# GRU on eight cores: reset gate, candidate and old state in a PSUM bank, input share turned once in 16 steps

## Chip, cores and metric

One Trainium2 chip, all 8 cores, two batch rows on each; the cores share nothing and run the same program. The time is that of the slowest core in device microseconds, median over the runs. TensorE multiplies into PSUM (8 banks), VectorE and ScalarE read and write PSUM and SBUF, GpSimd works in SBUF alone, SyncE starts the transfers.

## What is computed

Four layers on x (16 x 128 x 256, float32), each added to x: attention over channels, attention over tokens, a transformer block with 16 heads of 128, and a GRU over the 128 time steps. The change lies in the GRU:

```python
def cell(h, x):
    gi = x @ W_ih + b_ih
    gh = h @ W_hh + b_hh
    i_r, i_z, i_n = jnp.split(gi, 3, axis=-1)
    h_r, h_z, h_n = jnp.split(gh, 3, axis=-1)
    r = jax.nn.sigmoid(i_r + h_r)
    z = jax.nn.sigmoid(i_z + h_z)
    n = jnp.tanh(i_n + r * h_n)
    h_new = (1.0 - z) * n + z * h
    return (h_new, h_new)
```

`D` is 256, so `W_hh` is 256 x 768, and a core carries the states of its two rows through 128 steps, one after the other.

## The kernel before

The program is written out by hand: each engine has its own list of instructions, and semaphores (`wait_ge`, `then_inc`) hold them against one another. The recurrence is the last stage; `gru_set_up` clears its tables during the third layer, the rest follows the last feed-forward product.

**Layout.** The 256 units are cut into `QUADS` = 4 groups of `UNITS` = 64. Products put group j on partitions 32j and 32j + 1 (one for each batch row), 64 columns wide, so four narrow matmuls run side by side in TensorE. That is the row form. A transpose of 32 x 32 blocks on VectorE turns it into the column form, where every partition holds 4 states (`COLS` = 2 batch rows x 2 halves of a unit group). What comes next, a step's few elements, is done in columns; the states that TensorE loads as weights are columns too.

**One step**, with the lines of the instructions:

- TensorE, `gates(t)`: 24 matmuls of 2 weight columns by 64, in the order r, h, z, each 8 (L1664; the trace has two records for each). They wait for the last step's state (`state_s`), those of z also for `ni_turned`. A bank for each gate, in two copies by the parity of t: R 0 and 1, HID 2 and 3, Z 4 and 5; 6 and 7 take the input's blocks (`GI`).
- TensorE, `inject(t + 1)` behind them: the input share of the next step (x W_ih + b_ih) goes into the banks as two matmuls with 128 weight columns, an identity shifted by the step (L1659): 64 columns into R, 128 into Z, the second half of which is the share of the candidate.
- VectorE: the turn of the candidate's input share for the next step (L1759), then the turn of r (L1764), the turn of h (L1766), the first scan (L1769), the turn of z (L1771), the second scan (L1774). Sixteen steps of input share are made at once by `block_share` on TensorE (L1647), spread over steps 1 to 8 of a block, and moved to SBUF with the bias added by `take_block` (L1751) at steps 10 and 11.
- ScalarE: sigmoid of r in columns (L1719), sigmoid of z in rows (L1721), tanh (L1723).

**The scans.** `tensor_tensor_scan` with multiply and add runs state = a x state + b along the free dimension. The first, over `rz` and `thirds`, has three elements for each column: (0, h W_h), (1, bias of h), (r, input share); its third result is i_n + r (h_n + b). The second, over `z3` and a triple of `states`, has (0, n), (-1, h), (z, n): n, then h - n, then z (h - n) + n. ScalarE writes n into the first and third slot of a triple (a broadcast to 4 x 2), the new state lands in the middle slot of the next triple.

**Waits on VectorE and ScalarE.** The first scan waits for the sigmoid of r and the turn of h (`pair_s`), the second for tanh and the turn of z (`nz_s`). All of them are one instruction deep: each waits on the one or two semaphores named here.

Of the kernel before, what the change touches and what calls it, by code (L numbers as in the profile page):

```python
# [1611 lines left out]
class Recurrence:  # L1612


    R, HID, Z, GI = 0, 2, 4, 6
    PARTS = (slice(0, UNITS), slice(UNITS, 3 * UNITS))

    def __init__(self, m, sem):
# [6 lines left out]
        self.npre = w.take(3 * COLS)  # L1625
        self.res = w.take(B * D)
        self.gi = m.gi[:].rearrange("p c (g f) -> p c g f", g=4)
        names = ("cleared first bias block_ps gi injected r_ps h_ps z_ps ni_turned r_turned z_rows n_and_z r_and_hidden npre state "
                 "back_ps copied copied_too stored").split()
        (self.cleared, self.set_s, self.bias_s, self.block_ps, self.gi_s, self.injected, self.r_ps, self.h_ps, self.z_ps, self.ni_turned,  # L1630
         self.r_turned, self.z_rows_s, self.nz_s, self.pair_s, self.npre_s, self.state_s, self.back_ps, self.copied, self.copied_too,
         self.stored) = [sem("gru_" + n) for n in names]
        self.triples = lambda t: self.states[:, STRIDE * (t + 1):STRIDE * (t + 1) + 3 * COLS]
        self.triple = lambda t: self.triples(t).rearrange("p (c s) -> p c s", s=3)
        self.bank = lambda g, t: m.ps[:, g + t % 2, 0:UNITS]


def gru_tensor(nc, pe, m, s, feed):
    w_quads = m.w_hh[:].rearrange("p k (g j f) -> p k j g f", g=3, j=QUADS)
    w_r, w_z, w_h = w_quads[:, :, :, 0], w_quads[:, :, :, 1], w_quads[:, :, :, 2]  # L1640
    w_in = m.w_ih[:].rearrange("p k (g j f) -> p k j g f", g=3, j=QUADS)

# [9 lines left out]

    def inject(t):
# [62 lines left out]
def gru_scalar(nc, act, m, s):  # L1716
    for t in range(N):
        act.wait_ge(s.r_turned, t + 1)
        nc.scalar.activation(s.rz.rearrange("p (c s) -> p c s", s=3)[:, :, 2], s.r_cols[:, 0:COLS], ACT.Sigmoid).then_inc(s.pair_s, 1)  # L1719
# [3 lines left out]
        nc.scalar.activation(s.triple(t)[:, :, 0:3:2], s.npre.rearrange("p (c s) -> p c s", s=3)[:, :, 2:3].broadcast_to([P, COLS, 2]),  # L1723
# [17 lines left out]

def gru_vector(nc, dve, m, s):
    v = nc.vector
    spread = lambda x: x.rearrange("p (c k) -> p k c", k=KT)
    z_cols = s.z3.rearrange("p (c k s) -> p k c s", k=KT, s=3)[:, :, :, 2]
    third = lambda i: s.thirds.rearrange("p (c k s) -> p k c s", k=KT, s=3)[:, :, :, i]

    def take_block(c, part):

        dve.wait_ge(s.block_ps, 2 * (c + 1))  # L1750
        v.tensor_tensor(m.gi[:, c, (0, 2 * UNITS)[part]:(UNITS, 4 * UNITS)[part]], m.ps[:, s.GI + c % 2, s.PARTS[part]],  # L1751
                        m.gi_bias[:, 0, s.PARTS[part]], ALU.add).then_inc(s.gi_s, 1)

    dve.wait_ge(s.bias_s, 1)
# [69 lines left out]
```

## Time and profile before

| | |
|---|---|
| runs | 457.5, 460.15, 463.52 us (median 460.15) |
| profiled execution | span 454.7 us on the slowest core, 441.8 to 454.7 over the cores; no time of its own beside the span is listed |
| busy, share of the span | TensorE 88%, VectorE 59%, ScalarE 34%, GpSimd 7% |
| instructions | 18588, of them 8342 matmul records, 975 on VectorE, 627 on ScalarE |

The span runs from the first to the last instruction of a core. A time in the rows is a start in us from the beginning of the span, or a duration. A row of instructions in order of time merges neighbours of one line ("x48") and gives in brackets how long its engine had been idle and what released it. PEld is TensorE's loading of weights. Ends of matmuls are modelled.

### The profile page before, as it was taken

What the parts mean: (1) busy time and instruction counts of PE and PEld (TensorE: products, weight loads), DVE (VectorE), ACT (ScalarE), POOL (GpSimd) and SP (SyncE); (2) the same over time, 40 slices, a digit from 0 to 9 for tenths busy, and PEclk for the clock granted to TensorE, in tenths of its full rate; (3) what the DMA queues carried; (4) which work ended last, traced back from release to release, by engine and by line L of the source; (5) the groups of instructions that cost most, each with busy time, mean ns of one, the idle gap of its engine ahead of it and who ended that gap; (6) DMA issues with size and microseconds to landing.
All of it is one profiled execution on the core that took longest, in us unless ns stands there. A gap on an engine that the chain in (4) does not pass through costs nothing.

```text
span 454.7 us, 18588 instructions; the slowest of 8 cores (441.8 to 454.7 us)
## 1 busy us (share of the span) xinstructions
PE 398.5 (88%) x8342; PEld 306.9 (67%) x8342; DVE 268.9 (59%) x975; ACT 152.6 (34%) x627; POOL 33.0 (7%) x45
## 2 busy tenths in 40 slices
PE   6999998457699999988899898988989889898886
PEld 2567654223387999978877776767767777676765
DVE  5235633634435323423288787787878878787774
ACT  2212445127522323242433333333333333333332
POOL 6100000540002000201000000000000000000000
PEclk8556999688999999999999999999999999999998
DMA  5997000930000000000000000000000000000000
GB/s 124 273 253 221 4 1 10 406 138 1 0 2 1 0 1 2 0 2 1 2 3 5 4 4 3 5 5 4 4 4 4 5 4 4 5 4 3 5 4 25
DMA packets 9315, 17.61 MB, mean 39 GB/s; under 512 B 2963, under 2 KB 7443, under 8 KB 8980
## 3 DMA queue, kind: packets, MB, share of 16 engines
q1 hardware_dynamic: 8804, 16.24, 11.7%
q8 instruction: 65, 1.06, 1.0%
q10 hardware_dynamic: 432, 0.20, 0.2%
q14 instruction: 14, 0.11, 0.1%
HBM read 16.17 MB, written 0.26 MB: 36 GB/s over the span
## 4 chain that ended last, share of the span: by engine, by line
PE 38%; DVE 26%; issue 7%; POOL 0%; ACT 0%; POOLq 0%; DVEq 0%
PE ps L1664 15%; PE ps L1269 6%; DVE cond_w L1766 6%; DVE cond_w L1771 6%; DVE cond_w L1764 6%; DVE cond_w L1774 4%; PE ps L1659 4%; DVE cond_w L1769 4%; PE ps L1273 3%; PE ps L1316 2%; PE ps L1647 1%; PE ps L1283 1%; PE ps L1304 1%; PE ps L1489 1%; PE ps L1498 1%
## 5 line engine op out<-in xcount | busy, mean ns | idle before, releaser
L1664 PE MATMUL ps<-w_hh,cond_w 128*2 128x64 f32 x6144 | 109.3, 219 | 22.2 <-DVE cond_w L1774 17.4
L1664 PEld LDWEIGHTS ps<-w_hh,cond_w 128*2 128x2 f32 x6144 | 85.4, 85 | 46.5 <-DVE cond_w L1774 46.2
L1659 PE MATMUL ps<-gi,window 128*128 128x64 f32 (+1 forms) x512 | 91.1, 300 | 0.7 <-DVE gi L1751 0.7
L1659 PEld LDWEIGHTS ps<-gi,window 128*128 128x128 f32 x512 | 66.7, 190 | 17.3 <-issue 6.5
L1719 ACT ACTIVATE cond_w<-cond_w 128x4 f32<-128x4 f32 x128 | 26.6, 208 | 136.5 <-DVE cond_w L1764 136.5
L1764 DVE STREAM_TRANSPOSE cond_w<-ps 128x64 f32<-128x64 f32 x128 | 32.3, 252 | 35.4 <-PE ps L1664 35.3
L1759 DVE STREAM_TRANSPOSE cond_w<-ps 128x64 f32<-128x64 f32 x128 | 37.1, 290 | 2.5 <-PE ps L1659 0.9
L1766 DVE STREAM_TRANSPOSE cond_w<-ps 128x64 f32<-128x64 f32 x128 | 38.1, 298 | 0.0
L1771 DVE STREAM_TRANSPOSE cond_w<-cond_w 128x64 f32<-128x64 f32 x128 | 37.6, 294 | 0.0
L884 DVE TENSOR_REDUCE work<-ps 128x2 f32<-128x512 f32 x32 | 20.7, 688 | 18.9 <-PE ps L376 18.8
L1723 ACT ACTIVATE cond_w<-cond_w 128x8 f32<-128x8 f32 x128 | 26.8, 209 | 13.0
L1269 PE MATMUL ps<-work,big 128*128 128x128 f32 x256 | 30.2, 275 | 0.6 <-DVE work L1393 0.6
L1269 PEld LDWEIGHTS ps<-work,big 128*128 128x128 f32 x256 | 29.4, 192 | 0.9 <-DVE work L1393 0.8
L376 PE MATMUL ps<-big 32*128 32x256 f32 x128 | 29.2, 549 | 0.9 <-DVE work L884 0.8
L1721 ACT ACTIVATE cond_w<-ps 128x64 f32<-128x64 f32 x128 | 28.7, 225 | 0.0
L692 ACT ACTIVATE big<-ps 128x512 f32<-128x512 f32 x32 | 17.4, 595 | 27.9 <-PE ps L412 27.9
L1769 DVE TENSOR_TENSOR_SCAN cond_w<-cond_w 128x12 f32<-128x12 f32 x128 | 23.4, 183 | 4.4
L1774 DVE TENSOR_TENSOR_SCAN cond_w<-cond_w 128x12 f32<-128x12 f32 x128 | 23.4, 183 | 4.4
L376 PEld LDWEIGHTS ps<-big 32*128 32x128 f32 x128 | 20.0, 262 | 8.1 <-issue 3.2
L412 PE MATMUL ps<-big 32*128 32x256 f32 x128 | 20.7, 430 | 1.1 <-ACT big L692 1.1
L1348 ACT ACTIVATE work<-ps,cols 128x128 f32<-128x128 f32 x32 | 11.3, 366 | 26.2 <-DVE cols L1411 26.2
L1647 PE MATMUL ps<-w_ih,x3T 128*32 128x64 f32 (+1 forms) x256 | 19.7, 246 | 0.5 <-DVE x3T L1571 0.5
(187 smaller groups left out, 441.6 us busy)
## 6 DMA issues: line engine op xcount, KB each, us to landing
big<-in_L_cond_qkv_w SPq DMA_DIRECT2D x1, 6144.0 KB, 18.7
ring<-in_L_cond_out_w SPq DMA_DIRECT2D x1, 2048.0 KB, 11.8
ring<-in_L_cond_ffn_w SPq DMA_DIRECT2D x2, 1024.0 KB, 14.4
cond_w<-in_L_cond_ada_w SPq DMA_DIRECT2D x1, 1536.0 KB, 9.9
w_qkv<-in_L_cond_W_qkv SPq DMA_DIRECT2D x1, 768.0 KB, 9.1
w_ih<-in_L_cond_W_ih SPq DMA_DIRECT2D x1, 768.0 KB, 12.3
w_hh<-in_L_cond_W_hh SPq DMA_DIRECT2D x4, 192.0 KB, 8.1
cond_w<-in_L_cond_W_emb SPq DMA_DIRECT2D x1, 512.0 KB, 6.1
```

The costliest lines, as they stand in the source:

```text
L376: mm = nc.tensor.matmul(bank(A_BANKS[n % RING0], q * D, (q + 1) * D), q1[group(j), b, s, q * P:(q + 1) * P], kk[group(j), b, s, v], start= ...
L1269: mm = nc.tensor.matmul(bank(at, h * P, (h + 1) * P), s.wqkv[:, k, part, (4 * g + h) * P:(4 * g + h + 1) * P], s.x1T[:, k], start=(k == 0) ...
L1659: mm = nc.tensor.matmul(m.ps[:, g + t % 2, 0:s.gi[:, c, f].free_size()], m.window[:, B * at:B * at + P], s.gi[:, c, f], start=True, stop=F ...
L1664: return nc.tensor.matmul(m.ps[SLAB * j:SLAB * j + B, g + t % 2, 0:w.free_size()], state, w, tile_position=(0, SLAB * j), skip_group_check ...
L1721: nc.scalar.activation(s.z_rows, s.bank(s.Z, t), ACT.Sigmoid).then_inc(s.z_rows_s, 1)
L1723: nc.scalar.activation(s.triple(t)[:, :, 0:3:2], s.npre.rearrange("p (c s) -> p c s", s=3)[:, :, 2:3].broadcast_to([P, COLS, 2]), ACT.Tanh ...
L1759: v.transpose(third(2), m.ps[:, s.Z + t % 2, UNITS:2 * UNITS]).then_inc(s.ni_turned, 1)
L1764: v.transpose(spread(s.r_cols), s.bank(s.R, t)).then_inc(s.r_turned, 1)
L1766: v.transpose(third(0), s.bank(s.HID, t)).then_inc(s.pair_s, 1)
L1769: v.tensor_tensor_scan(s.npre, s.rz, s.thirds[:, 0:3 * COLS], 0.0, ALU.mult, ALU.add).then_inc(s.npre_s, 1)
L1771: v.transpose(z_cols, s.z_rows).then_inc(s.nz_s, 1)
L1774: v.tensor_tensor_scan(s.states[:, STRIDE * (t + 2) - 1:STRIDE * (t + 2) - 1 + 3 * COLS], s.z3[:, 0:3 * COLS], s.triples(t), 0.0, ALU.mult ...
```

## The change

ScalarE writes the sigmoid of r and tanh to bank 5 of PSUM (`OWN`), which the second copy of Z had; so Z has one copy. `rz` and a triple of `new` (in two copies) lie there, and VectorE copies the old state into the middle slot of the triple (`keep_old`, L1771 of the changed kernel). The scans then read one operand from PSUM, one from SBUF, and the second still writes `states` in SBUF. The bias of h goes into the HID bank by TensorE, so the first scan has two elements for each column, (0, h_n), (r, i_n), 8 in all. The input share of the candidate is turned in SBUF, once for 16 steps (`turn_inputs`, L1766 of the changed kernel, at step 12 of a block), into `sums`, whose two slots interleave with the turned h. `inject` becomes 12 narrow matmuls, 4 for each of r, h and z; those of z wait until the sigmoid of z has read the one Z bank. The turn of r writes its columns side by side.

```diff
-    R, HID, Z, GI = 0, 2, 4, 6
+    R, HID, Z, OWN, GI = 0, 2, 4, 5, 6
...
-        self.thirds = w.take(3 * UNITS)
-        self.rz = w.take(3 * COLS)
+        self.sums = w.take(3 * 2 * UNITS)
...
+        self.rz = m.ps[:, self.OWN, 0:2 * COLS]
+        self.new = lambda t: m.ps[:, self.OWN, STRIDE * (1 + t % 2):STRIDE * (1 + t % 2) + 3 * COLS]
+        self.npre = w.take(2 * COLS)
...
+        self.turn = lambda g, t: g if g == self.Z else g + t % 2
+        self.turned_cols = lambda cols: cols.rearrange("p (k c) -> p c k", k=KT)[:, 0:B]
+        self.sums_at = lambda t: 2 * UNITS * (t // STEPS % 2) + 2 * COLS * (t % STEPS)
+        self.slots = lambda at, i: self.sums[:, at:at + 2 * UNITS].rearrange("p (c k s) -> p k c s", k=KT, s=2)[:, :, :, i]
...
     def inject(t):
...
-        for g, f in ((s.R, slice(0, 1)), (s.Z, slice(2, 4))):
-            mm = nc.tensor.matmul(m.ps[:, g + t % 2, 0:s.gi[:, c, f].free_size()], m.window[:, B * at:B * at + P],
-                                  s.gi[:, c, f], start=True, stop=False, skip_group_check=True)
-        mm.then_inc(s.injected, 1)
+        for g, rows in ((s.R, s.gi[:, c, 0]), (s.HID, hidden_bias), (s.Z, s.gi[:, c, 1])):
+            if g == s.Z and t > 0:
+                pe.wait_ge(s.z_rows_s, t)
+            for j in range(QUADS):
+                product(g, t, j, m.ident[:, SLAB * j + B * at:SLAB * j + B * at + B], rows, start=True, stop=False)
...
-            if g == s.Z:
-                pe.wait_ge(s.ni_turned, t + 1)
...
-        nc.scalar.activation(s.rz.rearrange("p (c s) -> p c s", s=3)[:, :, 2], s.r_cols[:, 0:COLS], ACT.Sigmoid).then_inc(s.pair_s, 1)
+        nc.scalar.activation(s.rz.rearrange("p (b k s) -> p b k s", k=KT, s=2)[:, :, :, 1], s.turned_cols(s.r_cols),
+                             ACT.Sigmoid).then_inc(s.pair_s, 1)
...
-        nc.scalar.activation(s.triple(t)[:, :, 0:3:2], s.npre.rearrange("p (c s) -> p c s", s=3)[:, :, 2:3].broadcast_to([P, COLS, 2]),
+        nc.scalar.activation(s.new(t).rearrange("p (c s) -> p c s", s=3)[:, :, 0:3:2], s.npre.rearrange("p (c s) -> p c s", s=2)[:, :, 1:2].broadcast_to([P, COLS, 2]),
                              ACT.Tanh).then_inc(s.nz_s, 1)
...
+    def turn_inputs(c):
+
+        dve.wait_ge(s.gi_s, 2 * (c + 1))
+        v.transpose(s.slots(s.sums_at(STEPS * c), 1), m.gi[:, c, 2 * UNITS:3 * UNITS]).then_inc(s.in_turned, 1)
+
+    def keep_old(t):
+
+        dve.wait_ge(*((s.state_s, t) if t > 0 else (s.set_s, 1)))
+        v.tensor_copy(s.new(t).rearrange("p (c s) -> p c s", s=3)[:, :, 1], s.triple(t)[:, :, 1]).then_inc(s.old_s, 1)
...
     for t in range(N):
-        dve.wait_ge(s.injected, t + 1)
-        v.transpose(third(2), m.ps[:, s.Z + t % 2, UNITS:2 * UNITS]).then_inc(s.ni_turned, 1)
         c, at = divmod(t, STEPS)
+        keep_old(t)
         if c + 1 < BLOCKS and 10 <= at <= 11:
             take_block(c + 1, at - 10)
+        if c + 1 < BLOCKS and at == 12:
+            turn_inputs(c + 1)
...
-        v.transpose(spread(s.r_cols), s.bank(s.R, t)).then_inc(s.r_turned, 1)
+        v.transpose(s.r_cols, s.bank(s.R, t)).then_inc(s.r_turned, 1)
...
-        v.transpose(third(0), s.bank(s.HID, t)).then_inc(s.pair_s, 1)
+        v.transpose(s.slots(s.sums_at(t), 0), s.bank(s.HID, t)).then_inc(s.pair_s, 1)
...
-        v.tensor_tensor_scan(s.npre, s.rz, s.thirds[:, 0:3 * COLS], 0.0, ALU.mult, ALU.add).then_inc(s.npre_s, 1)
+        v.tensor_tensor_scan(s.npre, s.rz, s.sums[:, s.sums_at(t):s.sums_at(t) + 2 * COLS], 0.0, ALU.mult, ALU.add).then_inc(s.npre_s, 1)
...
-        v.tensor_tensor_scan(s.states[:, STRIDE * (t + 2) - 1:STRIDE * (t + 2) - 1 + 3 * COLS], s.z3[:, 0:3 * COLS], s.triples(t), 0.0,
+        dve.wait_ge(s.old_s, t + 1)
+
+        v.tensor_tensor_scan(s.states[:, STRIDE * (t + 2) - 1:STRIDE * (t + 2) - 1 + 3 * COLS], s.z3[:, 0:3 * COLS], s.new(t), 0.0,
                              ALU.mult, ALU.add).then_inc(s.state_s, 1)
```

VectorE in one step of the recurrence before (the scans are listed under the name SCALAR_TENSOR_TENSOR; `cond_w` is the SBUF area that holds the recurrence's tables, `ps` is PSUM; semaphores stand with the prefix gru_):

```order
L1759 STREAM_TRANSPOSE cond_w<-ps 128x2x32 [waits gru_injected]
L1764 STREAM_TRANSPOSE cond_w<-ps 128x2x32 [waits gru_r_ps]
L1766 STREAM_TRANSPOSE cond_w<-ps 128x2x32 [waits gru_h_ps]
L1769 SCALAR_TENSOR_TENSOR cond_w<-cond_w 128x12 [waits gru_r_and_hidden]
L1771 STREAM_TRANSPOSE cond_w<-cond_w 128x2x32 [waits gru_z_rows]
L1774 SCALAR_TENSOR_TENSOR cond_w<-cond_w 128x12 [waits gru_n_and_z]
```

The same step on VectorE with the change:

```order
L1771 COPY ps<-cond_w 128x4 [waits gru_state]
L1786 STREAM_TRANSPOSE cond_w<-ps 128x64 [waits gru_r_ps]
L1788 STREAM_TRANSPOSE cond_w<-ps 128x2x32 [waits gru_h_ps]
L1793 SCALAR_TENSOR_TENSOR cond_w<-ps,cond_w 128x8 [waits gru_r_and_hidden]
L1795 STREAM_TRANSPOSE cond_w<-cond_w 128x2x32 [waits gru_z_rows]
L1799 SCALAR_TENSOR_TENSOR cond_w<-cond_w,ps 128x12 [waits gru_old,gru_n_and_z]
```

The turn of the input share gives its place to the copy of the old state; both scans now have an operand in `ps`, and the second has two waits.

TensorE in one step before, from the products of one step to those of the next:

```order
L1664 MATMUL ps<-w_hh,cond_w 2x64 [waits gru_state]
L1664 MATMUL ps<-w_hh,cond_w 2x64 x15
L1664 MATMUL ps<-w_hh,cond_w 2x64 [waits gru_ni_turned]
L1664 MATMUL ps<-w_hh,cond_w 2x64 x7
L1647 MATMUL ps<-w_ih,x3T 32x128 x2
L1659 MATMUL ps<-gi,window 128x64
L1659 MATMUL ps<-gi,window 128x128
```

And with the change:

```order
L1661 MATMUL ps<-w_hh,cond_w 2x64 [waits gru_state]
L1661 MATMUL ps<-w_hh,cond_w 2x64 x23
L1654 MATMUL ps<-w_ih,x3T 32x64 x2
L1661 MATMUL ps<-gi,window 2x64 x4
L1661 MATMUL ps<-gi_bias,window 2x64 x4
L1661 MATMUL ps<-gi,window 2x64 [waits gru_z_rows]
L1661 MATMUL ps<-gi,window 2x64 x3
```

The 24 products keep their order and lose the wait in their midst; the two wide matmuls of the input share become three groups of four narrow ones, the last of which waits for the sigmoid of z.

## Rows read from the trace of the kernel before

**Rows 1.** The first line of the page.

```profile
span 454.7 us, 18588 instructions; the slowest of 8 cores (441.8 to 454.7 us)
```

**Rows 2.** Stretch of the recurrence: length, busy us (instructions) by engine, clock, DMA.

```profile
core 3: us, PE busy (x) PEld busy (x) DVE busy (x) ACT busy (x) POOL busy (x), PEclk, DMA share, GB/s
...
224.30:450.10 225.80, 201.99 (x6920) 160.93 (x6920) 178.10 (x784) 75.98 (x385) 0.00 (x0) 1.00 0.02 4
```

**Rows 3.** One step in order of time: start us, duration us, engine, line.

```profile
303.19 0.85 PE L1664 MATMUL ps<-w_hh,cond_w 128*2 128x64 f32 x48 [0.25 <-DVE cond_w L1774]
303.66 0.25 DVE L1764 STREAM_TRANSPOSE cond_w<-ps 128x64 f32<-128x64 f32 x1 [0.33 <-PE ps L1664]
303.88 0.30 DVE L1766 STREAM_TRANSPOSE cond_w<-ps 128x64 f32<-128x64 f32 x1
303.95 0.21 ACT L1719 ACTIVATE cond_w<-cond_w 128x4 f32<-128x4 f32 x1 [1.05 <-DVE cond_w L1764]
...
304.11 0.22 ACT L1721 ACTIVATE cond_w<-ps 128x64 f32<-128x64 f32 x1
304.21 0.18 DVE L1769 TENSOR_TENSOR_SCAN cond_w<-cond_w 128x12 f32<-128x12 f32 x1
304.36 0.29 DVE L1771 STREAM_TRANSPOSE cond_w<-cond_w 128x64 f32<-128x64 f32 x1
304.43 0.21 ACT L1723 ACTIVATE cond_w<-cond_w 128x8 f32<-128x8 f32 x1
304.69 0.18 DVE L1774 TENSOR_TENSOR_SCAN cond_w<-cond_w 128x12 f32<-128x12 f32 x1
304.79 0.28 DVE L1759 STREAM_TRANSPOSE cond_w<-ps 128x64 f32<-128x64 f32 x1
...
304.93 0.24 PE L1664 MATMUL ps<-w_hh,cond_w 128*2 128x64 f32 x4 [0.24 <-DVE cond_w L1774]
```

**Rows 4.** Two ACTIVATEs in a row on ScalarE, in order of time.

```profile
217.78 0.37 ACT L1531 ACTIVATE work<-ps,gb 128x128 f32<-128x128 f32 x1
...
218.03 0.38 ACT L1525 ACTIVATE work<-ps,cols 128x128 f32<-128x128 f32 x1
```

**Rows 5.** The first step, in order of time.

```profile
225.90 0.68 PE L1659 MATMUL ps<-gi,window 128*128 128x64 f32 x4 [0.70 <-DVE gi L1751]
...
226.52 0.87 PE L1664 MATMUL ps<-w_hh,cond_w 128*2 128x64 f32 x48
226.62 0.30 DVE L1759 STREAM_TRANSPOSE cond_w<-ps 128x64 f32<-128x64 f32 x1 [0.87 <-PE ps L1659]
```

**Rows 6.** ScalarE's groups by line and shape: busy us, mean ns of one.

```profile
L706 ACT ACTIVATE work<-X 128x256 f32<-128x256 f32 x2 | 0.8, 422 | 3.5 <-DVE X L902 3.5
...
L751 ACT ACTIVATE work<-ps 128x256 f32<-128x256 f32 x2 | 0.8, 384 | 3.5 <-PE ps L521 3.5
```

**Rows 7.** VectorE's groups by line and shape: busy us, mean ns of one.

```profile
L1437 DVE TENSOR_TENSOR work<-X,ps 128x256 f32<-128x256 f32 x2 | 0.8, 421 | 3.2 <-PE ps L1324 3.2
...
L988 DVE TENSOR_TENSOR work<-work 128x256 f32<-128x256 f32 x2 | 0.8, 420 | 0.1
L980 DVE COPY work<-ps 128x256 f32<-128x256 f32 x2 | 0.8, 416 | 0.0
...
L972 DVE COPY work<-cols 128x256 f32<-128x256 f32 x2 | 0.6, 294 | 0.1
```

**Rows 8.** The set-up's copy of 4 elements, in order of time, and GpSimd beside it.

```profile
136.74 1.04 POOL L1459 TENSOR_TENSOR work<-work,cols 128x512 f32<-128x512 f32 x1 [12.81 <-DVE cols L1416]
...
137.15 0.66 DVE L1739 COPY cond_w<-h 128x4 f32<-128x4 f32 x1
```

**Rows 9.** Two stretches, matmuls of L376 alone: busy us (records), granted clock.

```profile
12.00:40.00 28.00, 15.59 (x63) 10.34 (x64) 0.50 1.01 272
46.00:60.00 14.00, 9.02 (x48) 6.10 (x48) 1.00 0.01 3
```

More of the change, by code:

```diff
@@ L1621, in __init__ @@
         self.r_cols, self.z_rows = w.take(UNITS), w.take(UNITS)
-        self.thirds = w.take(3 * UNITS)
-        self.rz = w.take(3 * COLS)
+        self.sums = w.take(3 * 2 * UNITS)
         self.z3 = w.take(3 * UNITS)
-        self.npre = w.take(3 * COLS)
+        self.rz = m.ps[:, self.OWN, 0:2 * COLS]
+        self.new = lambda t: m.ps[:, self.OWN, STRIDE * (1 + t % 2):STRIDE * (1 + t % 2) + 3 * COLS]
+        self.npre = w.take(2 * COLS)
         self.res = w.take(B * D)
         self.gi = m.gi[:].rearrange("p c (g f) -> p c g f", g=4)
-        names = ("cleared first bias block_ps gi injected r_ps h_ps z_ps ni_turned r_turned z_rows n_and_z r_and_hidden npre state "
-                 "back_ps copied copied_too stored").split()
-        (self.cleared, self.set_s, self.bias_s, self.block_ps, self.gi_s, self.injected, self.r_ps, self.h_ps, self.z_ps, self.ni_turned,
+        names = ("cleared first set bias block_ps gi in_turned r_ps h_ps z_ps r_turned z_rows n_and_z r_and_hidden npre state "
+                 "back_ps copied copied_too stored old").split()
+        (self.cleared, self.first, self.set_s, self.bias_s, self.block_ps, self.gi_s, self.in_turned, self.r_ps, self.h_ps, self.z_ps,
          self.r_turned, self.z_rows_s, self.nz_s, self.pair_s, self.npre_s, self.state_s, self.back_ps, self.copied, self.copied_too,
[L1632 to L1635, printed above, removed]
+         self.stored, self.old_s) = [sem("gru_" + n) for n in names]
+        self.triple = lambda t: self.states[:, STRIDE * (t + 1):STRIDE * (t + 1) + 3 * COLS].rearrange("p (c s) -> p c s", s=3)
+        self.turn = lambda g, t: g if g == self.Z else g + t % 2
+        self.bank = lambda g, t: m.ps[:, self.turn(g, t), 0:UNITS]
+        self.turned_cols = lambda cols: cols.rearrange("p (k c) -> p c k", k=KT)[:, 0:B]
+        self.sums_at = lambda t: 2 * UNITS * (t // STEPS % 2) + 2 * COLS * (t % STEPS)
+        self.slots = lambda at, i: self.sums[:, at:at + 2 * UNITS].rearrange("p (c k s) -> p k c s", k=KT, s=2)[:, :, :, i]
 def gru_tensor(nc, pe, m, s, feed):
@@ L1651, in block_share, with product @@
             mm.then_inc(s.block_ps, 1)
+    def product(g, t, j, state, w, **flags):
+        return nc.tensor.matmul(m.ps[SLAB * j:SLAB * j + B, s.turn(g, t), 0:UNITS], state, w,
+                                tile_position=(0, SLAB * j), skip_group_check=True, **flags)
     def inject(t):
@@ L1671, in gates @@
         for g, w_g, done in ((s.R, w_r, s.r_ps), (s.HID, w_h, s.h_ps), (s.Z, w_z, s.z_ps)):
-            if g == s.Z:
-                pe.wait_ge(s.ni_turned, t + 1)
             for k in range(KT):
                 for j in range(QUADS):
-                    mm = product(g, t, j, state[:, k, :, 1], w_g[:, k, j], start=(g == s.HID and k == 0), stop=(k == KT - 1))
+                    mm = product(g, t, j, state[:, k, :, 1], w_g[:, k, j], start=False, stop=(k == KT - 1))
             mm.then_inc(done, 1)
```

23 lines of the change are left out of this document (12 added, 11 removed).

## Prediction

> **What bounds the kernel now.** I read the first line of the page, then a table of stages, then one step of the recurrence in order of time. The profiled execution has a span of 454.7 us on its slowest core [rows 1]; the median of the three runs is 460.15 us. What I work out below are differences, so I subtract them from 454.7 and carry them to 460.15 unchanged. The recurrence fills the stretch from 224.3 to 450.1 us, 225.8 us or half the span, with the granted clock at 1.00 throughout and GpSimd idle [rows 2]. The change touches nothing else that can matter.
>
> One step is shown in [rows 3]. Its first products start at 303.19, those of the next step at 304.93: 1.74 us, and 128 x 1.74 = 222.7 us, so the steps are all there is to this stage. A step's 48 matmul records come in three groups of 16: r, h, z. Four records take 0.24 us and 48 take 0.85, so each further one adds (0.85 - 0.24) / 44 = 0.0139 us. The r group then ends at 303.19 + 0.24 + 12 x 0.0139 = 303.60, the h group at 303.82, the z group at 304.04. Now the readers of the three groups: the turn of r starts at 303.66, the turn of h at 303.88, the sigmoid of z at 304.11. The gaps are 0.06, 0.06 and 0.07: each of the three instructions starts as soon as its own products are there, and nothing else holds it. (The turn of h starts 0.03 before the turn of r ends; after the second scan the next turn starts 0.08 before its end, at 304.79 against 304.87, so VectorE could have taken it earlier.)
>
> From there two branches run to the second scan at 304.69. The r branch: sigmoid of r (ends 304.16) and turn of h (ends 304.18), first scan 304.21 to 304.39, tanh 304.43 to 304.64. The z branch: z products to 304.04, sigmoid of z 304.11 to 304.33, turn of z 304.36 to 304.65. Both arrive within 0.01 us. The z branch is the later one and closes the whole step: 0.85 products, 0.07, 0.22 sigmoid, 0.03, 0.29 turn, 0.04, 0.18 scan, 0.06 to the next product, together 1.74. A reader who takes the first scan for part of that path, because VectorE's row is nearly full, should look at the turn of z: it starts 0.15 after the first scan's start, while the turn that follows the second scan starts 0.10 after that one's. What it waited for is the sigmoid of z, 0.03 before.
>
> **The change, part by part.** *Sigmoid of r and tanh write PSUM, first scan of 8.* All on the r branch. The nearest rows for ScalarE against PSUM are reads of 256 columns, 384 ns from PSUM and 422 from SBUF [rows 6]; a write there is not in the trace, so I bound it by -38 ns and +38 ns for each of the two instructions and take -38. The first scan loses 4 of 12 elements; its 0.18 cannot fall far, I take 0.01. The turn of h now writes with a step of 4 elements where it was 6: with a step of 6 a turn takes 0.30 even when it starts on an idle engine [rows 5], with a step of 2 it takes 0.25 [rows 3], so it gains 0 to 0.05. All of this makes the r branch earlier by 0.05 to 0.14 us, and the step no shorter: the z branch already ends 0.01 later. What is late next is the same turn of z. If the writes are the dearer bound, the sigmoid of r ends at 304.20 and costs at most 0.03 of the first scan's start, tanh another 0.04: the branch would then be up to 0.05 late, 128 x 0.05 = 6.4 us.
>
> *The z branch.* Its products are the same 24 matmuls in the same order, last in the group; its sigmoid still goes from PSUM to SBUF, its turn from SBUF to SBUF with a step of 6 elements. The wait on ni_turned before the z products goes, but the records run through at an even rate, so it cost nothing. Gain 0.
>
> *Second scan reads its addend from PSUM.* On the path, 128 times. With the second operand in PSUM a tensor_tensor of 256 takes 421 ns, with both in SBUF 420 [rows 7]: +1 ns. A copy of 256 takes 416 against 294 from SBUF: +122. The scan has two operands, as the tensor_tensor does, so I take +2 ns, 128 x 0.002 = 0.3 us, and keep 0 and +122 ns as ends. Here a page of the Trainium skill speaks against the change: "VectorE: DVE Perf Modes", in the section on the TRN2 errata, gives VectorE a fixed 58 cycles from SBUF and 120 from PSUM, by which each scan would take some 65 ns more (an estimate, 62 cycles at that page's 0.96 GHz) and the second scan alone 8.3 us over 128 steps. The tensor_tensor pair disagrees with it, the copy pair does not; it is a rival below.
>
> *Old state copied to PSUM.* Each step 4 elements on VectorE, in place of the turn of the input share (0.28). It may run between the second scan's end (304.87) and the next turn of r (303.66 + 1.74 = 305.40), 0.53 us. With a turn of 0.28 there the trace has 0.33 to spare before it [rows 3], and what a block adds (bias adds and, once in 16 steps, a turn of 0.30) lies in separate steps. Cover enough, cost 0. The one row of this shape took 0.66 us [rows 8]; that would end at 305.56 and make the turn of r 0.16 late. It ended with a GpSimd operation that ran beside it, and GpSimd is idle here [rows 2], so I leave it out of the sum.
>
> *Input share by 12 small matmuls.* 24 records for 4, each some 0.0139, together 0.33 us; R and h (16 records) follow the z products directly and start by 304.26, z (8 records) waits for the sigmoid of z to free the single Z bank, 304.33 + 0.04 for the wait, and ends about 304.37 + 0.24 + 4 x 0.0139 = 304.67. Queued behind that wait on TensorE are only the next step's products, which wait for the second scan until 304.93 anyway. Cost 0, with 0.26 to spare. The extra matmul of a block's share stands ahead of R and h and uses the same slack. Before the first step the order is plain: the four wide records start at 225.90 and the first products at 226.52 [rows 5], 0.62 us; 24 narrow ones need 0.33. Gain 0.3 us, once. The turn of a block's input share at the start, and the first copy, run beside these matmuls.
>
> *Second wait before the second scan.* In the order the wait on the old state stands ahead of the one that matters and was met half a step before. Cost 0.
>
> Sum: -0.3 + 0.3 = 0.0 us. 454.7 stays 454.7, and 460.15 stays about 460.2.
>
> **The rivals.** *A, PSUM reads are dear (slower).* If a VectorE instruction with an operand in PSUM pays a fixed sum, both scans pay it. I price it at the middle of the two pairs, 0.06 us. The first scan ends at 304.45, tanh at 304.70 (304.66 if its write gains 38 ns), the second scan starts 0.05 (0.01) later and takes 0.06 more: 0.07 to 0.11 per step, 9.0 to 14.1 us, so 469.2 to 474.3. It decides from the point where the first scan loses the 0.01 that the r branch has to spare, or at once through the second scan. For it: the copy pair. Against it: the tensor_tensor pair, and the turns of h (PSUM) and z (SBUF), 0.30 and 0.29 [rows 3]. The page named above states this rule; its figure would give about the same.
>
> *B, the sigmoid of z is held by ScalarE, not by its products (faster).* It starts 0.16 after the sigmoid of r. If the write of that one to SBUF held it, a write to PSUM moves it, the turn of z and the second scan up by 0.038: 128 x 0.038 = 4.9 us, 455.3. "ScalarE: Activation LUTs" in the Trainium skill (the section "Step-by-step: what each stage is for") says that PSUM is the lower-latency destination; no row here shows it. Against B: two ACTIVATEs elsewhere stand 0.25 apart with 0.37 each, an overlap of 0.12 [rows 4], and here it is 0.05; and the equal gaps of 0.06 to 0.07 behind all three groups.
>
> *C, the clock falls.* TensorE now loads no wide weights in this stage and waits once more in each step. At a granted clock of 0.50 the same matmul takes 15.59 / 63 = 0.247 us, at 1.00 it takes 9.02 / 48 = 0.188 [rows 9], a third more: 0.85 becomes 1.12, and with all steps 128 x 0.27 = 35 us, 495. Against it: the records it issues grow from 52 to 72 a step.
>
> *D, the change doesn't do what it says*: the r branch is shortened but wasn't late. That is my forecast itself.
>
> **How the numbers follow.** Forecast, no change: 0.76. A 0.11, B 0.08, C 0.02, the copy or a write late (slower) 0.03. A change under 2%, 9.2 us or 72 ns a step, is about what a measurement of this kernel can't tell from nothing. B stays inside that, with a small tail of 0.05 in which more than one thing turns out cheaper; most of A, C and the late copy lie outside: slower 0.15, same 0.80. The range takes in B and the cheap end of A, 455.0 to 470.0, and leaves out about 0.15.
>
> **What would show it.** Right: a step of 1.74 us; the sigmoid of z 0.06 to 0.07 behind the last z product; the turn of z still ending last before the second scan, with tanh ending 0.05 or more before; both scans near 0.18; the r branch idle where it gained. Wrong: a scan over 0.22 (A); the sigmoid of z earlier against the z products (B), or these themselves ending earlier; a granted clock under 1.00 between 224 and 450 us (C); a turn of r that waits for the copy.

## The result, and the profile after

The changed kernel takes 508.77 us (median of 4 runs, 503.14 to 510.85), the kernel before 458.82 (4 runs, 455.31 to 463.52). The ratio is 1.107, with a 95% interval of 1.093 to 1.120: slower by a tenth, far outside the predicted range. Ratios and intervals, here and below, compare only executions in which no half of the chip's cores ran slow as a whole; for some kernels of the experiments too few were left for a ratio, and there the length of the recurrence in the profile decides.

The page of the changed kernel, lines that answer to [rows 1] and to the table ahead of the change:

```profile
span 505.9 us, 23851 instructions; the slowest of 8 cores (488.7 to 505.9 us)
...
PE 392.9 (78%) x10902; PEld 290.3 (57%) x10902; DVE 262.3 (52%) x981; ACT 148.0 (29%) x627; POOL 33.0 (7%) x45
...
q8 instruction: 85, 1.39, 1.2%
...
## 4 chain that ended last, share of the span: by engine, by line
PE 36%; DVE 21%; issue 15%; ACT 2%; POOL 0%; DVEq 0%; POOLq 0%
```

The span is 51.2 us longer. TensorE has 10902 matmul records where it had 8342, and is busy for a smaller share. In the chain that ended last, "issue" (time in which the engine waited for nothing that the profile shows) is 15% where the page of before has 7%. Queue 8, which brings instructions, moved 85 blocks and 1.39 MB; the page of before has 65 and 1.06 MB. One block is 16 KB, and 65 x 256 is about TensorE's 2 x 8342 load and matmul records, 85 x 256 its 2 x 10902.

The stretch of the recurrence, to set beside [rows 2]:

```profile
core 1: us, PE busy (x) PEld busy (x) DVE busy (x) ACT busy (x) POOL busy (x), PEclk, DMA share, GB/s
230.50:500.00 269.50, 190.17 (x9404) 140.19 (x9393) 169.74 (x785) 70.86 (x382) 0.00 (x0) 1.00 0.02 5
```

269.5 us in place of 225.8, at the same granted clock of 1.00 and with a little less busy time on VectorE (169.7 us for 178.1). Counted from the first new state to the last, the stage takes 269.4 us where it took 221.8: 47.6 us, nearly all of the difference of the spans; the rest lies ahead of it, as the first step starts 3.5 us later on this core than on the one shown before. The other cores agree: the stage takes 265.0 to 274.4 us on the eight of them, and took 221.8 to 222.0 before.

Now the steps themselves, in order of time, to be read against [rows 3]:

```profile
301.62 0.73 PE L1661 MATMUL ps<-w_hh,cond_w 128*2 128x64 f32 x37 [0.25 <-DVE cond_w L1799]
302.09 0.25 DVE L1786 STREAM_TRANSPOSE cond_w<-ps 128x64 f32<-128x64 f32 x1 [0.33 <-PE ps L1661]
...
303.40 0.33 PE L1661 MATMUL ps<-w_hh,cond_w 128*2 128x64 f32 x10 [1.06 <-issue]
...
303.82 0.22 ACT L1730 ACTIVATE cond_w<-ps 128x64 f32<-128x64 f32 x1 [1.27 <-PE ps L1661]
...
304.08 0.29 DVE L1795 STREAM_TRANSPOSE cond_w<-cond_w 128x64 f32<-128x64 f32 x1 [1.27 <-ACT cond_w L1730]
...
304.41 0.18 DVE L1799 TENSOR_TENSOR_SCAN cond_w<-cond_w,ps 128x12 f32<-128x12 f32 x1
...
304.64 0.85 PE L1661 MATMUL ps<-w_hh,cond_w 128*2 128x64 f32 x48 [0.25 <-DVE cond_w L1799]
305.12 0.25 DVE L1786 STREAM_TRANSPOSE cond_w<-ps 128x64 f32<-128x64 f32 x1 [0.33 <-PE ps L1661]
...
305.34 0.30 DVE L1788 STREAM_TRANSPOSE cond_w<-ps 128x64 f32<-128x64 f32 x1
...
305.40 0.18 ACT L1727 ACTIVATE ps<-cond_w 128x4 f32<-128x4 f32 x1 [1.28 <-DVE cond_w L1786]
...
305.56 0.22 ACT L1730 ACTIVATE cond_w<-ps 128x64 f32<-128x64 f32 x1
305.68 0.17 DVE L1793 TENSOR_TENSOR_SCAN cond_w<-ps,cond_w 128x8 f32<-128x8 f32 x1
305.82 0.29 DVE L1795 STREAM_TRANSPOSE cond_w<-cond_w 128x64 f32<-128x64 f32 x1
...
305.84 0.29 PE L1661 MATMUL ps<-gi,window 128*2 128x64 f32 x8
305.88 0.18 ACT L1732 ACTIVATE ps<-cond_w 128x8 f32<-128x8 f32 x1
306.14 0.18 DVE L1799 TENSOR_TENSOR_SCAN cond_w<-cond_w,ps 128x12 f32<-128x12 f32 x1
306.36 0.17 DVE L1771 COPY ps<-cond_w 128x4 f32<-128x4 f32 x1
...
306.38 0.39 PE L1661 MATMUL ps<-w_hh,cond_w 128*2 128x64 f32 x13 [0.25 <-DVE cond_w L1799]
...
307.40 0.67 PE L1661 MATMUL ps<-w_hh,cond_w 128*2 128x64 f32 x34 [0.63 <-issue]
```

The step that starts at 304.64 is whole. Its 48 products take 0.85, the turn of r starts 0.48 behind the first of them, and the next step's products start at 306.38: 1.74 us, as in [rows 3]. The step before it, at 301.62, breaks off after 37 of its 48 records. The other 11 follow at 303.40, 1.06 us later, with no engine named as the cause ("issue"), and the sigmoid of z, its turn and the second scan all move with them: 3.02 us for this step. The step at 306.38 breaks off after 13 records and goes on at 307.40. The wait list of the stretch from 240 to 490 us shows the sum of such stops:

```profile
engine line waited for: us in total, times, longest us
...
PEld ps L1661 <- issue: 54.0, 65, 1.3
...
PE ps L1661 <- issue: 41.7, 56, 1.1
```

In 250 us the matmuls stand still 56 times without a named cause, 41.7 us together; before, the list has no such row for this stage's matmuls. What ends the stops? The instruction queue between 303 and 312 us, in 40 slices of 0.225 us:

```profile
GB/s 0 0 0 0 0 0 0 73 0 0 0 0 0 0 0 0 0 0 0 0 0 0 0 0 73 0 0 0 0 0 0 0 0 0 0 0 0 0 0 0
...
q8 instruction: 2, 0.03, 1.7%
```

Two blocks came in these 9 us, in the slices from 304.58 and from 308.40. In the records they begin at 304.59 and 308.57 and take 1.3 and 1.2 us. The whole stage has 72 stops of over 0.2 us without a wait; counted in TensorE's load and matmul records, every distance from one to the next is 256 (once 512). That is the theory to test, **S**: TensorE's instructions arrive in blocks of 256, a block takes some 3.6 us to be had, and a kernel that uses them faster stands still at the end of each block. Steps without a stop (55 of 127) have a median of 1.735 us, with or without a block's matmul; the 72 steps with one have a mean of 2.394. 72 x (2.394 - 1.735) = 47.4 us is nearly the whole loss of 47.6.

### The profile page after: what moved, and what is told of

It is laid out like the page before. It is cut to its first block, busy times and chain, and to the rows that moved or that the text cites. A ratio compares the mean times of both kernels' runs of the same rounds, so it can differ in the third digit from the quotient of the medians.

```text
span 505.9 us, 23851 instructions; the slowest of 8 cores (488.7 to 505.9 us)
## 1 busy us (share of the span) xinstructions
PE 392.9 (78%) x10902; PEld 290.3 (57%) x10902; DVE 262.3 (52%) x981; ACT 148.0 (29%) x627; POOL 33.0 (7%) x45
## 3 DMA queue, kind: packets, MB, share of 16 engines
q8 instruction: 85, 1.39, 1.2%
## 4 chain that ended last, share of the span: by engine, by line
PE 36%; DVE 21%; issue 15%; ACT 2%; POOL 0%; DVEq 0%; POOLq 0%
PE ps L1661 19%; PE ps L1269 6%; DVE cond_w L1795 5%; DVE cond_w L1788 5%; DVE cond_w L1799 4%; DVE cond_w L1786 4%; DVE cond_w L1793 3%; PE ps L1273 3%; PE ps L1316 2%; PE ps L1283 1%; PE ps L1304 1%; ACT cond_w L1730 1%; PE ps L1489 1%; PE ps L1498 1%; PE ps L1654 1%
## 5 line engine op out<-in xcount | busy, mean ns | idle before, releaser
L1661 PE MATMUL ps<-gi,window 128*2 128x64 f32 x2048 | 89.7, 219 | 21.9 <-issue 13.8
L1727 ACT ACTIVATE ps<-cond_w 128x4 f32<-128x4 f32 x128 | 22.8, 178 | 162.3 <-DVE cond_w L1786 162.3
L1661 PEld LDWEIGHTS ps<-gi,window 128*2 128x2 f32 x2048 | 44.9, 83 | 42.9 <-ACT cond_w L1730 23.2
L1786 DVE STREAM_TRANSPOSE cond_w<-ps 128x64 f32<-128x64 f32 x128 | 32.0, 250 | 58.8 <-PE ps L1661 57.5
L1661 PE MATMUL ps<-gi_bias,window 128*2 128x64 f32 x1024 | 49.5, 219 | 6.4 <-issue 6.4
L1788 DVE STREAM_TRANSPOSE cond_w<-ps 128x64 f32<-128x64 f32 x128 | 38.4, 300 | 9.6 <-PE ps L1661 9.6
L1661 PEld LDWEIGHTS ps<-gi_bias,window 128*2 128x2 f32 x1024 | 27.3, 84 | 7.9 <-issue 7.9
L376 PE MATMUL ps<-big 32*128 32x256 f32 x128 | 30.6, 570 | 0.8 <-DVE work L884 0.8
L1732 ACT ACTIVATE ps<-cond_w 128x8 f32<-128x8 f32 x128 | 23.0, 179 | 11.1 <-DVE cond_w L1793 1.3
L376 PEld LDWEIGHTS ps<-big 32*128 32x128 f32 x128 | 20.9, 275 | 8.3 <-issue 3.4
L1799 DVE TENSOR_TENSOR_SCAN cond_w<-cond_w,ps 128x12 f32<-128x12 f32 x128 | 22.8, 178 | 4.7
L1793 DVE TENSOR_TENSOR_SCAN cond_w<-ps,cond_w 128x8 f32<-128x8 f32 x128 | 22.2, 173 | 5.0
L1771 DVE COPY ps<-cond_w 128x4 f32<-128x4 f32 x128 | 21.3, 167 | 4.4
```

The lines of the kernel that those rows point to most:

```text
L376: mm = nc.tensor.matmul(bank(A_BANKS[n % RING0], q * D, (q + 1) * D), q1[group(j), b, s, q * P:(q + 1) * P], kk[group(j), b, s, v], start= ...
L1661: return nc.tensor.matmul(m.ps[SLAB * j:SLAB * j + B, s.turn(g, t), 0:UNITS], state, w, tile_position=(0, SLAB * j), skip_group_check=True ...
L1727: nc.scalar.activation(s.rz.rearrange("p (b k s) -> p b k s", k=KT, s=2)[:, :, :, 1], s.turned_cols(s.r_cols), ACT.Sigmoid).then_inc(s.pai ...
L1732: nc.scalar.activation(s.new(t).rearrange("p (c s) -> p c s", s=3)[:, :, 0:3:2], s.npre.rearrange("p (c s) -> p c s", s=2)[:, :, 1:2].broa ...
L1786: v.transpose(s.r_cols, s.bank(s.R, t)).then_inc(s.r_turned, 1)
L1788: v.transpose(s.slots(s.sums_at(t), 0), s.bank(s.HID, t)).then_inc(s.pair_s, 1)
```

## The experiments

The rivals to S are these: **P**, the operands or writes in PSUM are dear; **N**, the wait of z's narrow matmuls for the one Z bank holds TensorE; **T**, the added matmuls cost TensorE's own time; **M**, only matmuls count, not instructions. "Before" and "changed" say which kernel an edit starts from.

**Changed, input share wide again.** Everything else of the change stays: the PSUM writes, both scans, the copy, the one Z bank.

```diff
-            for j in range(QUADS):
-                product(g, t, j, m.ident[:, SLAB * j + B * at:SLAB * j + B * at + B], rows, start=True, stop=False)
+            nc.tensor.matmul(m.ps[:, s.turn(g, t), 0:UNITS], m.window[:, B * at:B * at + P], rows, start=True, stop=False,
+                             skip_group_check=True)
```

> The changed kernel with the input share of each step brought in by 3 matmuls of 128 weight columns in place of 12 of 2 columns; all else of the change stays. TensorE executes 108 instructions a step (116 in half of them) in place of 144 (152). Theory S, TensorE's supply of instructions: the trace of the changed kernel has a stop of TensorE after each 256 of its instructions, and 256 of them come every 3.7 us; 112 on average need 1.61 us, less than a step, so the stops go, a step takes 1.73 to 1.74 us and the time is 0.99 to 1.00 of the kernel before. Rival P, operands in PSUM: they all remain, so the time stays near 1.10. Rival N, the narrow matmuls themselves (their row of waits, the z group behind the sigmoid): they are gone, so 1.00 as well.

Measured: 461.44 us against 459.64, with no ratio; the stage takes 223.8 us. The page's first line and its instruction queue:

```profile
span 457.1 us, 19243 instructions; the slowest of 8 cores (444.6 to 457.1 us)
...
q8 instruction: 67, 1.10, 1.0%
```

And the only row that the wait list has for its matmuls (PE) from 240 to 440 us:

```profile
PE ps L1661 <- DVE cond_w L1799: 0.2, 1, 0.2
```

No row of the matmuls names "issue" any more. (The weight loads keep one of 5.0 us in 25 short waits, which the kernel before has too.) With the 36 instructions a step 45.6 of the 47.6 us are gone. P falls, since all writes and reads in PSUM are still there.

**Changed, only z narrow**, and **only r and h narrow.** The same edit for two of the three gates (shown), or for one (with `g == s.Z`). The first kernel has N's wait in front of its narrow matmuls and few instructions; the second has many instructions, and no narrow matmul of its input share stands behind that wait.

```diff
+            if g != s.Z:
+                nc.tensor.matmul(m.ps[:, s.turn(g, t), 0:UNITS], m.window[:, B * at:B * at + P], rows, start=True, stop=False,
+                                 skip_group_check=True)
+                continue
```

> The changed kernel with narrow matmuls for z alone, the four that stand behind the wait for the sigmoid of z; r and h are brought in by one wide matmul each. 120 instructions a step, 124 on average. Theory S: 124 / 256 x 3.7 = 1.79 us a step at most, so 1.00 to 1.015 of the kernel before, with short stops after each 256 instructions. Rival N in the form that the wait of the z group holds TensorE up: nearly the whole loss stays, 1.08 to 1.11.

> The changed kernel with narrow matmuls for r and h, which wait for nothing, and one wide for z. 132 instructions a step, 136 on average. Theory S: 136 / 256 x 3.7 = 1.97 us a step, (1.97 - 1.74) x 128 = 29 us, so 1.05 to 1.07 of the kernel before, between this kernel and the changed one in proportion to the instructions. Rival N with the wait of z: 1.00.

Measured: z narrow 460.46 us, ratio 1.001 (0.992 to 1.010). N falls. With r and h narrow 477.5 us, ratio 1.043 (1.027 to 1.060), a little under what I expected. Of its 41 stops 24 fall on the products. The row of its narrow matmuls and products, from 240 to 440 us:

```profile
PE ps L1661 <- issue: 9.7, 22, 0.9
```

**Before, 10 and 5 idle narrow matmuls.** The kernel before, with nothing of the change, given 40 or 20 instructions a step that write columns no one reads.

```diff
+        for i in range(10):
+            j = i % QUADS
+            nc.tensor.matmul(m.ps[SLAB * j:SLAB * j + B, s.HID + t % 2, 256:256 + UNITS], m.ident[:, 0:B], s.gi[:, c, 0],
+                             start=True, stop=True, tile_position=(0, SLAB * j), skip_group_check=True)
```

> The kernel before with 10 narrow matmuls a step added behind the input share; they write columns that nothing reads, nothing waits for them, and they take some 0.28 us of TensorE while it waits for the state. 144 instructions a step, 148 on average, as in the changed kernel. Theory S: 148 / 256 x 3.7 = 2.14 us a step, 1.09 to 1.12 of the kernel before, with a stop after each 256 instructions. Rivals P and N: 1.00, since no operand moves and nothing waits.

> The kernel before with 5 idle narrow matmuls a step in place of 10: 124 instructions a step, 128 on average. Theory S (256 instructions per 3.5 to 3.7 us): 1.75 to 1.85 us a step, 1.00 to 1.03 of the kernel before, with stops in a part of the 256s. If idle matmuls cost by their TensorE time and not by their number, 1.00 here and no stops, and the ten of the run before would have cost twice what five cost; by theory S the cost has a threshold near 120 instructions a step and is not in proportion to the matmuls added.

Measured: with 10, 493.36 us, ratio 1.085 (1.072 to 1.098), under the 1.09 to 1.12 expected; with 5, 467.61 against 457.26, no ratio, the stage 228.1 us with a mean step of 1.796 and 15 stops, inside the expected 1.75 to 1.85. Five cost the stage 6.2 us and ten 44.8, far more than twice that: not in proportion to the matmuls, as S had it. The wait list of the one with 10, from 240 to 440 us, the first rows of its matmuls:

```profile
PE ps L1668 <- issue: 11.1, 20, 0.9
PE ps L1659 <- issue: 3.3, 6, 0.8
```

Here too every distance between stops is 256 records or a multiple. Not all is stops, though: 55 steps with a stop have a mean of 2.379 us, 55 x (2.379 - 1.742) = 35.0 of the stage's 44.8 us. The steps that also carry a block's matmul take 1.94 on average even without one, so T has a share there: products stand behind matmuls that no longer fit between two steps.

**Before, one idle wide matmul of 192 columns, then of 64.** TensorE time without instructions (4 a step).

```diff
+        nc.tensor.matmul(m.ps[:, s.HID + t % 2, 256:256 + 3 * UNITS], m.ident, m.gi_bias[:, 0], start=True, stop=True,
+                         skip_group_check=True)
```

> The kernel before with one idle wide matmul a step added behind the input share, 128 weight columns by 192 columns: TensorE is busy with it for 0.3 us, as with the ten narrow ones, but it is 4 instructions, not 40. Theory S: 108 instructions a step, no stops, 1.00 of the kernel before. Rival T, TensorE's time in the gap before the state: 1.08 as with ten narrow ones.

Measured: 469.31 us, ratio 1.034 (1.016 to 1.051). This missed. TensorE's matmuls in order of time:

```profile
303.92 0.85 PE L1666 MATMUL ps<-w_hh,cond_w 128*2 128x64 f32 x48
304.60 0.39 PE L1647 MATMUL ps<-w_ih,x3T 128*32 128x128 f32 x4
...
305.47 0.49 PE L1662 MATMUL ps<-gi_bias,window 128*128 128x192 f32 x2
305.89 0.85 PE L1666 MATMUL ps<-w_hh,cond_w 128*2 128x64 f32 x48
...
307.22 0.49 PE L1662 MATMUL ps<-gi_bias,window 128*128 128x192 f32 x2
307.64 0.57 PE L1666 MATMUL ps<-w_hh,cond_w 128*2 128x64 f32 x28
```

The idle matmul holds the next products back for 0.42 us (305.47 to 305.89), more than the 0.3 I had reckoned with. The step that carries a block's matmul (303.92 to 305.89) takes 1.97 us, the one behind it 1.75. No stop of the 256 kind is the cause: but for one, the 57 steps over 1.80 us are those with a block's matmul, and T is true there. As a control it was too large, so the next one has 64 columns (`256:256 + UNITS`, `m.gi_bias[:, 0, 0:UNITS]`).

> The kernel before with one idle wide matmul of 128 weight columns by 64 behind the input share in every step (TensorE time without many instructions: 108 records a step, 116 in the steps with a block's matmul, two of 128 x 64 and two loads more; some 0.22 us of TensorE by the wide matmuls of the changed kernel with wide input share). It stands in for the control with 192 columns, which was too large for the steps that also carry a block's matmul. Instruction supply (S): 108 and 116 records a step stay under a block of 256 in 3.5 to 3.7 us, no stop behind 256 records, ordinary steps 1.74 to 1.76 us, the steps with a block's matmul as in the changed kernel with wide input share, 1.80 to 1.82; ratio 1.00 to 1.015. TensorE time (T): the ten idle narrow matmuls took about as much of TensorE and cost 8.5%, so 1.06 to 1.09, ordinary steps near 1.9 or more.

Measured: 453.84 us against 458.83, no ratio; the stage 224.2 us, ordinary steps 1.745, no stop. Its matmuls in order of time:

```profile
300.69 0.85 PE L1666 MATMUL ps<-w_hh,cond_w 128*2 128x64 f32 x48
301.47 0.71 PE L1659 MATMUL ps<-gi,window 128*128 128x64 f32 x4
302.02 0.33 PE L1662 MATMUL ps<-gi_bias,window 128*128 128x64 f32 x2
302.44 0.85 PE L1666 MATMUL ps<-w_hh,cond_w 128*2 128x64 f32 x48
```

The idle matmul follows the input share at 302.02 and the next products still start 1.75 us behind the last ones. So TensorE had room for it, and what cost the changed kernel its tenth is not T; its own stop-free steps of 1.735 us say the same.

**Before, 28 waits long met.** Instructions without matmul or weights.

```diff
+        for _ in range(28):
+            pe.wait_ge(s.set_s, 1)
```

> The kernel before with 28 waits on a semaphore that is long met, behind the input share in every step, on TensorE: instructions that carry no matmul and no weights. 104 + 28 = 132 instructions a step, 140 in the steps with a block's matmul, as many as in the changed kernel with r and h narrow (132 and 140), which cost 4.3%. Instruction supply (S): the supply counts instructions of every kind, so a block of 256 is used up in 1.9 steps and there are stops, now after fewer than 256 matmul records (about 256 x 104 / 132 = 202) and still with one fetch for 256 instructions of all kinds, intervals 3.5 to 3.7 us, mean step 1.84 to 1.92, ratio 1.03 to 1.06. A supply or a queue that counts matmuls alone (rival M), or TensorE's own time (rival T): no stops, as many fetches as before by T but steps of 1.74 us, ratio 1.00 to 1.01. Should each wait take longer than the 0.021 us of the one seen on VectorE, so that 28 of them end after the second scan (more than some 0.6 us together), all steps are later by the same amount without stops in the products; then the run says nothing on S.

Measured: 500.46 us, ratio 1.090 (1.074 to 1.106), and no stop: the case that I had set apart, in which the run says nothing on S's limit. Matmuls and second scan of one step:

```profile
326.09 0.71 PE L1659 MATMUL ps<-gi,window 128*128 128x64 f32 x4
...
326.81 0.18 DVE L1776 TENSOR_TENSOR_SCAN cond_w<-cond_w 128x12 f32<-128x12 f32 x1
...
327.41 0.85 PE L1666 MATMUL ps<-w_hh,cond_w 128*2 128x64 f32 x48 [0.60 <-DVE cond_w L1776]
```

The second scan ends at 326.99 and the products start 0.42 later: the 28 waits, which the records have as 14 instructions of two each, follow each other at 0.106 us and end behind the scan in all 127 steps. It tells one thing apart: the stage has 13664 load and matmul records and 1768 waits, 15432 / 256 = 60.3, and 60 blocks came (53 before, 13664 / 256 = 53.4). Instructions of every kind are counted; M falls.

**Before, sigmoid of z written to PSUM.** Does the z branch close the step, as the prediction read it?

```diff
-        self.r_cols, self.z_rows = w.take(UNITS), w.take(UNITS)
+        self.r_cols = w.take(UNITS)
+        self.z_rows = lambda t: m.ps[:, self.R + t % 2, UNITS:2 * UNITS]
```

> The kernel before with the sigmoid of z written to PSUM (unused columns of the bank of r that has just been read) and turned from there. By my account of the step the z branch ends last, by 0.014 us, and the r branch, unchanged, stands right behind it. A write to PSUM took 178 ns where one to SBUF took 208, so the z branch gets 0.03 shorter, and the step only 0.014, then waiting for tanh: 1.728 us, 128 x 0.014 = 1.8 us, ratio 0.996. If the z branch did not bind: 1.000 and 1.742 us.

Measured: 455.7 us, ratio 0.996 (0.990 to 1.001), step 1.732 us. Turn and sigmoid of z, mean ns of one behind the busy time:

```profile
L1772 DVE STREAM_TRANSPOSE cond_w<-ps 128x64 f32<-128x64 f32 x115 | 34.3, 299 | 0.0
...
L1722 ACT ACTIVATE ps<-ps 128x64 f32<-128x64 f32 x115 | 23.9, 208 | 0.0
```

The sigmoid is 17 ns shorter than before (225), the step 10. The time of the whole kernel can't tell this from nothing, but the step is 1.731 to 1.733 us on all eight cores, where it was 1.742. The branch did close the step.

**Changed, wide for r and z, bias of h back in the first scan (12 elements), sigmoid of z in PSUM.** An attempt at a version that keeps what the change shortened, at 104 instructions a step. The edit is that of the first experiment without h, that of the one above, and three slots for two in `sums`, `rz` and `npre`:

```diff
-        for g, rows in ((s.R, s.gi[:, c, 0]), (s.HID, hidden_bias), (s.Z, s.gi[:, c, 1])):
+        for g, rows in ((s.R, s.gi[:, c, 0]), (s.Z, s.gi[:, c, 1])):
```

> The changed kernel with the input share in 2 wide matmuls (r and z), the bias of h kept in the first scan (12 elements again, so nothing of it goes through TensorE), and the sigmoid of z in PSUM: 104 instructions a step as before the change, and both branches with ScalarE's writes in PSUM. Theory S with my account of the step: no stops; the z branch is 0.03 shorter, the r branch with tanh at 945 + 9 ns ends before it, so a step of 1.70 to 1.71 us, 4 to 5 us less than the kernel before, ratio 0.988 to 0.992. If operands in PSUM cost anything that the profile hides, 1.00 or more.

Measured: 455.88 us, ratio 1.000 (0.994 to 1.006), step 1.727. I had hoped for more; the sigmoid of z, with both ends in PSUM, gains 16 ns on the changed kernel's 224 and not 30, and the turn behind it takes 297 where the changed kernel's took 291:

```profile
L1800 DVE STREAM_TRANSPOSE cond_w<-ps 128x64 f32<-128x64 f32 x115 | 34.2, 297 | 0.0
...
L1731 ACT ACTIVATE ps<-ps 128x64 f32<-128x64 f32 x115 | 23.9, 208 | 0.0
```

The stages of the last two versions take 220.6 and 220.7 us, against 221.8 before. That is 1.2 us of some 450, too little for the runs to show: neither is shown to beat the kernel before.

The dose, counted in the profiled executions. "Wants" is the time in which 256 instructions would be used at the kernel's own stop-free step, "gets" the stage's time for 256, and "stops" are those of over 0.2 us:

```
kernel                     instr a step (with block)  wants us  gets us  stops  mean step us
before                     104 (112)                  4.15      4.16      0     1.747
changed, all wide          108 (116)                  3.99      4.04      1     1.762
before + wide 64           108 (116)                  4.00      4.05      0     1.765
changed, z narrow          120 (128)                  3.60      3.70      9     1.784
before + 5 narrow          124 (132)                  3.50      3.61     15     1.796
changed, r and h narrow    132 (140)                  3.29      3.60     41     1.905
before + 10 narrow         144 (152)                  3.02      3.65     55     2.099
changed                    144 (152)                  3.02      3.69     72     2.121
```

Whoever wants a block in 4 us gets it; from 3.6 us down the time that one takes stays at 3.6 to 3.7, whichever kernel asks and whatever the instructions are for.

## Why the prediction was wrong

**The failed step** is "Input share by 12 small matmuls ... Cost 0, with 0.26 to spare". The TensorE time in it was right: in the whole step above the last records of the input share start at 305.84 and end at 306.13, 0.25 before the next products. But 24 records for 4 were weighed by their time alone. With their loads they are 40 instructions more in each step, 104 to 144, and these have to be brought. Rival C even named the growth, "from 52 to 72 a step", and used it for the clock only. Before, a block of 256 lasted 4.16 us; the change asked for one in 3.02 and got one in 3.69. 0.67 us for every 256 of 18704 instructions are 49 us. The experiments show it from both sides: 45.6 of the 47.6 us go when only these matmuls are made wide again, and 10 idle narrow ones, as many instructions, cost the kernel before 44.8 us, 35.0 of them in stops. None of the prediction's signs of being wrong looks there: they ask for a longer scan, a sigmoid or products that move, a lower clock, a turn that waits, and not for TensorE standing still in the midst of its products. A page of the Trainium skill, "Runtime: NRT & Kernel Launch", in the section "Instruction fetch mechanics", describes such blocks of 16 KiB or 256 instructions, fetched in sequence while the last are run, and takes their cost as mostly hidden. The trace agrees on the blocks (85 for 1.39 MB, stops 256 apart) and disagrees on the hiding: 47 us.

**The reading of the step held.** In the steps without a stop the z branch still closes: by medians behind the start of the turn of r, tanh ends at 0.945 and the turn of z at 0.994, 0.05 later, as the prediction had it for a shortened r branch. Such a step takes 1.735 us, 7 ns less than before. What the r branch gained was put too high, at 0.05 to 0.14: tanh ended at 0.982 before, so it is 0.037 earlier. The sigmoid of r ends 0.033 earlier, but the first scan does not start earlier (0.559 behind the start of the turn of r, 0.555 before), since it also needs the turn of h, which ends at 0.524 where it ended at 0.521. Only what the scan and tanh saved themselves counts; the upper end of 0.14 added up the sigmoid and the turn of h, which run side by side.

**Sigmoid of r and tanh in PSUM.** Taken at -38 ns each; the groups of the changed kernel give 178 and 179, against 0.21 us each in [rows 3], 30 ns less:

```profile
L1727 ACT ACTIVATE ps<-cond_w 128x4 f32<-128x4 f32 x128 | 22.8, 178 | 162.3 <-DVE cond_w L1786 162.3
...
L1732 ACT ACTIVATE ps<-cond_w 128x8 f32<-128x8 f32 x128 | 23.0, 179 | 11.1 <-DVE cond_w L1793 1.3
...
L1799 DVE TENSOR_TENSOR_SCAN cond_w<-cond_w,ps 128x12 f32<-128x12 f32 x128 | 22.8, 178 | 4.7
L1793 DVE TENSOR_TENSOR_SCAN cond_w<-ps,cond_w 128x8 f32<-128x8 f32 x128 | 22.2, 173 | 5.0
L1771 DVE COPY ps<-cond_w 128x4 f32<-128x4 f32 x128 | 21.3, 167 | 4.4
```

**Scans.** The second was put at +2 ns, with 0 and +122 as ends; it takes 178 ns where it took 183 (0.18 in [rows 3]), below the lower end. The first, 8 elements long, takes 173, the 0.01 that was allowed; with 12 elements and its first operand in PSUM (the last version above) it takes 182. Nor does a price hide ahead of the second scan: it starts 0.035 behind the end of the turn of z, 0.034 before. The fixed price that the Trainium skill gives for PSUM operands ("VectorE: DVE Perf Modes", the section on the TRN2 errata) isn't seen in these instructions, and rival A falls.

**Copy of the old state.** 167 ns, at 306.36 beside the products, hidden; the 0.66 of [rows 8] was GpSimd's doing or that of the place, which no run here tells apart. **Turn of h**: the closer step gains nothing, 0.30 as in [rows 3]. **Second wait**: met early, 0.

**Rivals B and C.** The sigmoid of z starts 0.445 behind the turn of r, where it started 0.446: its products hold it, not ScalarE, and B falls. That the write to PSUM is the shorter one, as "ScalarE: Activation LUTs" in the Trainium skill says (the section "Step-by-step: what each stage is for"), is true (208 to 178 ns) and doesn't decide here. C falls as the cause: the core shown loses its 47.6 us at a granted clock of 1.00. Its sign did come on other cores, though. On six of the eight the granted share is 0.98 or 0.99 from 236 to 480 us, as the clock fell to the lower of its two levels, 1.2 GHz, one to three times, in a stage in which TensorE keeps stopping. In the profiles of the kernel before and of all the experiments it never fell there, on any core. The two cores without a fall take 268.1 and 269.4 us, within the 265.0 to 274.4 of the six, so it is no large part of the loss.

**Left open**: why a block takes 3.6 to 3.7 us to be had. The trace of the changed kernel gives the parts. Over the 72 stops the next transfer begins 1.09 us (median) after TensorE goes on, a transfer takes 0.9 to 1.4 us (median 1.10), and TensorE goes on 1.3 to 1.6 us after its end (median 1.45); together 3.64 us. On the other seven cores the three medians lie within 0.1 us of these. So one transfer at a time is on its way, and it begins only when the engine has gone on with the block before. What is done in the 1.09 us ahead of a transfer and the 1.45 us behind it no run here shows.

## What to carry to other kernels

Count the instructions that a change adds on an engine, not only their time: here many short matmuls, each hidden by itself, used up a block of 256 faster than one could be brought. A stop with "issue" as its cause in the midst of equal instructions, at a fixed distance in records, is its mark, and the instruction queue's count tells how near a kernel is to it. Where such a stage is full, one wide matmul that does the work of four narrow ones is the cheaper form even though it multiplies by zeros.

## What the runs showed of the hardware that was not expected

- TensorE's instructions, waits included, come in blocks of 256 (16 KB); in this kernel's recurrence, once the engine uses them faster, one is had every 3.6 to 3.7 us, 14 ns an instruction, while the 48 products with their 48 loads run in 0.85 us, 9 ns an instruction, as long as the block lasts.
- Waits that are long met still cost TensorE time: 28 of them, 14 instructions of two waits each in a row, follow each other at 0.106 us an instruction.
- ScalarE's small sigmoid of r is 30 ns shorter when it reads SBUF and writes PSUM in place of SBUF (208 to 178), and the sigmoid of z 16 or 17 shorter when it reads PSUM and writes PSUM in place of SBUF (224 or 225 to 208).
- A scan of 12 elements with one operand in PSUM takes 178 to 182 ns, with both in SBUF 183.
